# A cross attention whose 28 key tiles are all made before its eight units of attention

**Trace summary.** The page is one execution under the profiler, slowest core; times in us unless marked ns, Lnnn a source line. Parts: engine busy times, 40 slices in busy tenths (PEclk is TensorE's granted clock), DMA queues, the critical chain, the costliest instruction groups (busy, mean ns, idle before and its releaser), DMA issues. The chain is left out here.

```text
span 5453.8 us, 70261 instructions
## 1 busy us (share of the span) xinstructions
PE 3981.6 (73%) x24690; PEld 2979.0 (55%) x24770; DVE 3071.1 (56%) x7667; ACT 2242.4 (41%) x4366; POOL 739.1 (14%) x629
## 2 busy tenths in 40 slices
PE   4777957779577795677956778668786777766777
PEld 3545745467454574545745456455564556645566
DVE  3653666536655366653666536665376644656446
ACT  2542434534345244452444524444234443344433
POOL 0040000500005000040001400014000130012300
PEclk9888978889789897897977979789797897878888
DMA  4201021010210102201012010110001110021100
GB/s 172 53 4 62 4 50 48 4 62 4 50 48 4 63 3 50 51 1 65 19 32 51 20 46 25 30 47 35 31 25 35 42 62 4 25 37 40 62 4 26
DMA packets 76384, 204.38 MB, mean 37 GB/s; under 512 B 18650, under 2 KB 53740, under 8 KB 72428
## 3 DMA queue, kind: packets, MB, share of 16 engines
q1 hardware_dynamic: 76012, 199.52, 12.5%
HBM read 146.46 MB, written 0.52 MB: 27 GB/s over the span
## 5 line engine op out<-in xcount | busy, mean ns | idle before, releaser
L278 ACT ACTIVATE arena<-arena,small 128x1601 f32<-128x1601 f32 (+1 forms) x400 | 653.6, 1634 | 335.3 <-DVE small L325 334.7
L322 DVE TENSOR_SCALAR_CACHE_REDUCE arena<-scores_banks 128x1601 f32<-128x1601 f32 (+1 forms) x272 | 495.8, 1823 | 258.4 <-PE scores_banks L238 258.4
L238 PE MATMUL scores_banks<-ctx_cols,arena 128*128 128x512 f32 (+2 forms) x1152 | 464.3, 550 | 54.7 <-PEq L1619 23.5
L260 PE MATMUL bank_d<-arena,ctx_rows 128*128 128x128 f32 (+3 forms) x3744 | 465.5, 283 | 4.3 <-DVE arena L1691 4.3
L260 PEld LDWEIGHTS bank_d<-arena,ctx_rows 128*128 128x128 f32 (+1 forms) x3744 | 445.4, 198 | 6.9 <-DVE arena L1691 5.8
L179 POOL TENSOR_TENSOR stat<-stat,weights 128x1 f32<-128x1 f32 x96 | 52.8, 550 | 2828.8 <-DVE stat L170 2682.6
L1331 POOL TENSOR_TENSOR row_numbers<-row_numbers,weights 128x8 f32<-128x8 f32 (+1 forms) x224 | 367.9, 1645 | 389.7 <-DVE row_numbers L1376 388.5
L260 PE MATMUL bank_d<-arena 128*128 128x128 f32 (+1 forms) x3328 | 406.7, 279 | 12.4 <-DVE arena L600 12.4
L260 PEld LDWEIGHTS bank_d<-arena 128*128 128x128 f32 (+1 forms) x3328 | 384.6, 193 | 31.1 <-DVE arena L600 26.1
L238 PEld LDWEIGHTS scores_banks<-ctx_cols,arena 128*128 128x128 f32 (+1 forms) x1152 | 213.2, 195 | 303.9 <-issue 268.9
L238 PE MATMUL scores_banks<-arena 128*128 128x512 bf16 (+1 forms) x952 | 249.4, 390 | 168.8 <-DVE arena L322 92.6
(11 more groups left out here) (323 smaller groups left out, 7918.6 us busy)
## 6 DMA issues: line engine op xcount, KB each, us to landing
weights<-in_weights SPq DMA_DIRECT2D x16, 4096.0 KB, 13.0
arena<-arena SPq DMA_DIRECT2D x1024, 50.0 KB, 2.2
arena<-in_experts SPq DMA_DIRECT2D x8, 3072.0 KB, 9.9
ctx_cols<-in_ctxT SPq DMA_DIRECT2D x18, 800.5 KB
ctx_rows<-in_ctx SPq DMA_DIRECT2D x18, 768.0 KB
weights<-in_weights SPq DMA_DIRECT2D x1, 11866.5 KB, 43.1
arena<-in_folds SPq DMA_DIRECT2D x1, 5248.0 KB, 15.3
arena<-in_seen SPq DMA_DIRECT2D x16, 200.1 KB, 3.3
```

Of the source, the lines that this page charges most:

```text
L238: mm = pe.matmul(M.psS[0:rows, a:a + m], queries(u, s), keys(u, a, m), start=True, stop=True)
L260: mm = pe.matmul(M.psD[:, 0:rows], values(u, j), pt[0:m, j * P:j * P + rows], start=(j == 0), stop=(j == len(tiles) - 1))
L278: act.activation(buf(u, s), buf(u, s), ACT.Exp, bias=col(0, u, s), scale=scale, accum_out=total(u, s)).then_inc(probs.sem, 1)
L322: ins = dve.tensor_scalar(buf(u, s), ps, 1.0, None, ALU.mult, ALU.max, accum_out=col(2, u, s))
```

**Old kernel.**

| What | Value |
|---|---|
| Median of three runs | 5444.15 us |
| The profiled execution, its own time | 5455.53 us |
| Its span in the profile | 5453.8 us |
| TensorE busy, share of the span | 3981.6 us, 73% |
| VectorE | 3071.1 us, 56% |
| ScalarE | 2242.4 us, 41% |
| GpSimd | 739.1 us, 14% |
| Granted TensorE clock, 297 to 325 us (tiles 0 to 7) | 0.87 |
| 325 to 344 us (to tile 13) | 0.76 |
| 344 to 381 us | 0.71 |
| 381 to 420 us | 1.00 |
| TensorE busy, 344 to 381 us | 26.95 of 37.00 us |

**Computes.**

```python
def _L1_xattn_ref(x, latents, mask, ...):      # x: context 16 x 1601 x 128, latents 16 x 64 x 128
    DIM, DIM_HEAD, HEADS, SCALE = (128, 64, 8, 8.0)
    x = layer_norm(x, ln_x_w, ln_x_b)
    latents = layer_norm(latents, ln_l_w, ln_l_b)
    q = latents @ Wq
    kv = jnp.concatenate([x, latents], axis=1) @ Wkv
    k, v = jnp.split(kv, 2, axis=-1)
    q, k, v = map(to_heads, (q, k, v))
    q = l2norm(q) * q_scale
    k = l2norm(k) * k_scale
    sim = jnp.einsum('bhid,bhjd->bhij', q, k) * SCALE
    sim = jnp.where(full_mask, sim, max_neg)
    attn = jax.nn.softmax(sim)
    out = jnp.einsum('bhij,bhjd->bhid', attn, v)
    return layer_norm(out @ Wo, ln_o_w, ln_o_b)     # Wo and the value weights are multiplied beforehand
```

**Modification.** All 28 tiles are made first, in four banks, and the eight units follow with no tile between them. A tile is normalised two steps behind its projection instead of one, and turned three steps behind instead of two; there are four buffers of normalised keys instead of three, and the second batch's mask is made two steps after the first's. Cut: the scalar engine's loops change as the tensor engine's do.

```diff
-R2_ROWS, R2_KN, R2_Q, R2_QSQ = 0, 2 * NK * P, 2 * NK * P + 1536, 2 * NK * P + 2048
+R2_ROWS, R2_KN, R2_Q, R2_QSQ = 0, 2 * NK * P, 2 * NK * P + 2048, 2 * NK * P + 2560
+def normalised_in(n):
+    return [n - 2] if 2 <= n < 2 * NK + 2 else []
+def turned_in(n):
+    return [n - 3] if 3 <= n < 2 * NK + 3 else []
 def turn_order():
...
-B_STEPS = [[16, 17, 18, 19], [20, 21, 22, 23], [24, 25, 26], [27, 28, 29]]
...
-    kn = [M.away(1, R2_KN + 512 * i, 512) for i in range(3)]
+    kn = [M.away(1, R2_KN + 512 * i, 512) for i in range(4)]
     def key_bank(n):
-        return ([M.psS[:, MAIN:], M.psA[:, :], M.psS[:, 0:512], M.psS[:, 512:1024]][n % 4] if n < NK
-                else [M.psS[:, MAIN:], M.psA[:, :]][n % 2])
+        return [M.psS[:, MAIN:], M.psA[:, :], M.psS[:, 0:512], M.psS[:, 512:1024]][n % 4]
...
             def project(n):
                 if n >= 4:
-                    pe.wait_ge(kn_made.sem, kn_made.at(n - 3 if n < NK else n - 1))
+                    pe.wait_ge(kn_made.sem, kn_made.at(n - 3))
...
             def key_step(n):
                 turn_rows(n + 2)
                 if n < 2 * NK:
                     project(n)
-                if n >= 2:
-                    turn_keys(n - 2)
+                for m in turned_in(n):
+                    turn_keys(m)
...
-            for n in range(NK + 2):
+            for n in range(2 * NK + 3):
                 key_step(n)
...
             for s in range(10):
-                steps = B_STEPS[s] if s < 4 else []
                 if s < 8:
                     score(s)
-                if len(steps) > 0:
-                    key_step(steps[0])
                 if s >= 2:
                     weigh(s - 2)
-                if len(steps) > 1:
-                    key_step(steps[1])
...
             def norm_keys(n):
-                if n >= 3:
-                    dve.wait_ge(turned.sem, turned.at(at_turn[("k", n - 3)] + 1))
+                if n >= 4:
+                    dve.wait_ge(turned.sem, turned.at(at_turn[("k", n - 4)] + 1))
             def key_step(n):
                 if n < 2 * NK:
                     square_sums(n)
-                if 1 <= n <= 2 * NK:
-                    norm_keys(n - 1)
+                for m in normalised_in(n):
+                    norm_keys(m)
...
-                if n == 12:
-                    make_mask(0)
+                if n in (12, 14):
+                    make_mask((n - 12) // 2)
             for s in range(10):
...
                 if s < 8:
                     maximum(s)
-                if len(steps) > 0:
-                    key_step(steps[0])
                 if s >= 2:
                     keep(s - 2)
...
-                if s == 1:
-                    make_mask(1)
```

More of the change, by code:

```diff
@@ L1039, in tile @@
     def tile(n):
-        for what, m in (("x", n + 2), ("k", n - 2)):
-            if 0 <= m < 2 * NK and not (what == "x" and m % NK == NK - 1):
-                order.append((what, m))
-    for n in range(NK + 2):
+        if n + 2 < 2 * NK and (n + 2) % NK != NK - 1:
+            order.append(("x", n + 2))
+        order.extend(("k", m) for m in turned_in(n))
+    for n in range(2 * NK + 3):
         tile(n)
[L1045 to L1052, removed]
+    order.extend(("p", u, c) for u in range(8) for c in range(4))
     return {what: i for i, what in enumerate(order)}
-B_STEPS = [[16, 17, 18, 19], [20, 21, 22, 23], [24, 25, 26], [27, 28, 29]]
 def cross1(nc, M, batch_seen, weights):
@@ L1148, in turn_keys @@
                 for c in range(4):
-                    mm = pe.transpose(bank[:, P * c:P * c + m], kn[n % 3][0:m, P * c:P * (c + 1)],
+                    mm = pe.transpose(bank[:, P * c:P * c + m], kn[n % 4][0:m, P * c:P * (c + 1)],
                                       M.w("ident")[0:m, 0:m])
@@ L1224, in _ @@
                     turn_weights(s - 1, 1)
-                if len(steps) > 2:
-                    key_step(steps[2])
                 if 1 <= s <= 8:
@@ L1229, in _ @@
                     turn_weights(s - 1, 3)
-                if len(steps) > 3:
-                    key_step(steps[3])
         @block.scalar
@@ L1272, in key_step @@
                     square(n)
-                if n >= 2:
-                    move_keys(n - 2)
+                for m in turned_in(n):
+                    move_keys(m)
             def exponential(u):
@@ L1380, in norm_keys @@
                 dve.wait_ge(rn.sem, rn.at(n + 1))
-                if n >= 3:
-                    dve.wait_ge(turned.sem, turned.at(at_turn[("k", n - 3)] + 1))
-                dve.tensor_tensor(heads(kn[n % 3][0:m, :]), heads(key_bank(n)[0:m, :]),
+                if n >= 4:
+                    dve.wait_ge(turned.sem, turned.at(at_turn[("k", n - 4)] + 1))
+                dve.tensor_tensor(heads(kn[n % 4][0:m, :]), heads(key_bank(n)[0:m, :]),
                                   stat_cols(n, 1)[0:m].unsqueeze(2).broadcast_to((m, 8, 64)),
```

**After the run.** Slower: a run takes 0.72% more time than it did.

The changed kernel takes 5487.91 us, the median of five runs (5484.33 to 5489.6), against 5456.06 us for the kernel before in five runs: a ratio of 1.0072, with a 95% interval of 1.0056 to 1.0087. It is slower by 0.7% (the two medians alone are 32 us, 0.6%, apart).

What follows compares the result with a forecast made beforehand. TensorE was taken to bound the units, GpSimd to hold back the tiles; 29.5 + 7 + 4 + 6.5 + 28.8 = 75.8 us against 71.5, some 30 us over 8 rounds, gave 5,470 us, range 5,400 to 5,530.

Steps and rivals of the forecast that it cites:

- The prediction's sum: From tile 13's inverse norm to the fifth unit's maximum: 29.5 + 7 + 4 + 6.5 + 28.8 = 75.8 us against 71.5.
- 7 us of scaling on top: GpSimd scales the first batch's rows between tiles 16 and 19, all on the path: about 7 us.
- 4 us for a low clock: While GpSimd holds the tiles back, TensorE idles and its clock should be down: 4 us charged.
- the pace of 2.11 us: Tiles 14 to 27 each take 2.11 us, as an undisturbed tile did from 324.13 to 326.24: 29.5 us for 14.
- From the last inverse norm to the first maximum: Stretch of 1.63 us of power, a normalisation, a transposition and a score, estimated at 6.5 us.
- the steady pace less two weightings: Four units at 8.97 us, 35.9, less two weightings of 3.6 us that the first two units lack: 28.8 us.
- TensorE bounds the first units too: Attention units take 8.97 us, VectorE waiting 3.51 us for scores, so TensorE was taken as the bound.
- The way to the other side: Four banks and later normalisation keep TensorE at full clock, tiles go at 1.64 us: near 5,395 us; faster 0.27.
- The prediction's 30 us: Whole run: 4 us more in each of 8 rounds, some 30 us or 0.5% slower; slower 0.48.

**Why the prediction was right, and by which terms it was not.**

The prediction said 5,470 us, slower by 0.5%, within 5,400 to 5,530. Measured were 5487.91 us, a ratio of 1.0072. The main cause is the one that it named, that tiles and units which had covered each other's waits now run one after the other. With the order alone changed, and the later tiles still in two banks, the kernel took 5640.03 us, 188 us more than before; the four banks with the later normalisation gave back 152 us. Two losses that they left uncovered were each larger than what the change cost: TensorE's low clock in the first three units (with its gaps filled by useless products the changed kernel fell to 5434.58 us, under the kernel before) and GpSimd's scaling of the first batch's rows (put behind the last inverse norm, it fell to 5439.61 us). With the scaling so placed and seven of the useless products it took 5401.9 us.

The prediction's sum runs from the start of tile 13's inverse norm to the fifth unit's maximum. Its 75.8 us came out at 76.4 in the first round and 74.9 on the mean of the eight. That it came so close is luck, as errors in its terms cancel (times are those of the first round where nothing else is said):

- The tiles 14 to 27 were put at 40.5 us: 2.11 us each, 7 us of scaling on top, and 4 us for a low clock. They took 31.4. The step that failed is the pace of 2.11 us, taken from tiles among which VectorE had other work (the statistics of the rows): eight inverse norms ran back to back in 12.84 us, 1.6 each. The scaling was on the path as said, but only in part: with it put behind the last inverse norm the tiles still took 27.7 us, since GpSimd then waited for VectorE's sums, some 2 us a tile.
- The low clock was charged to the tiles, while GpSimd holds them back. It was 1.00 there, and fell as the tiles ran out, to 0.63 from 372 to 381 us and 0.73 from 381 to 400. That the clock would be low in this stretch was right, its place was wrong, and its size was near: 4 us were charged, and with TensorE's gaps filled 6.5 us came off, all behind the last tile; on the mean of eight rounds it was 4.5.
- From the last inverse norm to the first maximum 6.5 us were estimated. It took 9.1 us with the scores at 5.33 us, and 6.7 us where the fillers held the clock.
- Four units were put at 28.8 us, the steady pace less two weightings that the first units lack. They took 35.9 us, and 34.5 on the mean of eight rounds. The step that failed is that TensorE bounds the first units too: with no weighting to do it waits. The turned weights of the first unit stood still for 3.8 us behind the exponential of the second on ScalarE; with only that order turned round the kernel took 5463.52 us and this part 30.5 us. With only the gaps filled the part took 31.8 us. The two overlap, as the third unit's scores ran at the full clock in both, and they were not tried together.
- The way to the other side was that TensorE stays busy enough for the full clock and the tiles go at the pace of the power. For the tiles half of it came true: the clock held, and where no scaling stood between them the powers ran back to back. What it overlooked is what comes behind the tiles.
- Nothing was said of the first 14 tiles; from tile 0 to tile 13 they took 34.5 us before and 33.1 after, 1.3 us less (34.5 again with the order alone changed, so it is the later normalisation and turning, with their fourth buffer, that saves). The mean of 4.6 us from tile 13 on thus comes to 3.2 us a round, 26 us in eight rounds, of 33.6 between the spans of the two profiled executions. Most of the rest, 6.3 us, lies behind the last round's last unit, where the two kernels have the same code; its cause is not shown. So the prediction's 30 us were right to within what this comparison can tell.

Left open: neither fillers nor a later scaling was tried in the kernel before, though its clock was 0.71 from 344 to 381 us. So the comparison of those kernels with it says what the loss consisted of, and not which order is the better one at a clock that is held.

**What to carry to other kernels.**

Taking apart two interleaved stages makes each pay for its own waits (188 us here, until the first stage was given more banks and longer lags), and it lays bare the ramp of the second and whatever a slow engine did unnoticed in the first; look for both in the trace before, at the places where an engine's queue holds work that is not urgent. Where a stage drains into one that begins with a dependent chain, look at the granted clock of the first units, and price them from rows at the level that the gaps will leave. When a forecast is a sum of stretches, check each stretch against the trace afterwards, as a right total can hide errors of 7 and 9 us that cancel; and check it in every repeat, as the first of eight rounds here was 1.4 us slower than their mean.

**What the runs showed of the hardware that was not expected.**

Work on TensorE that nobody reads made the changed kernel 1.0% faster: eleven products a round, each of 0.9 to 1.1 us, took 53 us off. The four of them that stood among the tiles gave nothing there (31.5 us against 31.4). And the clock can stay low for long with the same pattern of work: in the run with the order alone changed TensorE repeated projections of 2.07 to 2.08 us with idle times of some 1.15 us between, from 349 to 364 us, and rose only then, with a projection of 1.12 us at 366.70. The runs do not show what made it rise at that point.
